# Four PSUM banks for maxima and projections and two for scores, in a four-layer kernel on eight cores

## The chip, the cores and the metric

The kernel runs on the 8 cores of one Trainium2 chip, in one launch. The metric is device time in microseconds of the slowest core. The cores don't exchange data; two of them share a batch element.

## The reference

Four blocks follow each other, each with a residual and a layer norm: an attention with low-rank projections and rotary positions (16 heads of 64), a mixture of 8 experts, a causal attention with a polynomial in place of the softmax, and a chain of quantised linear layers. The change touches the first one, on x of 4 x 1024 x 128 in float32:

```python
h = (x - mu) * jax.lax.rsqrt(var + LN_EPS) * ln_scale + ln_bias
c_q = h @ w_down_q.T
c_kv = h @ w_down_kv.T
q = (c_q @ w_up_q.T).reshape(b, s, H, DH).transpose(0, 2, 1, 3)
k = (c_kv @ w_up_k.T).reshape(b, s, H, DH).transpose(0, 2, 1, 3)
v = (c_kv @ w_up_v.T).reshape(b, s, H, DH).transpose(0, 2, 1, 3)
q = _apply_rope_subspace(q, DR)
k = _apply_rope_subspace(k, DR)
scores = jnp.einsum('bhqd,bhkd->bhqk', q, k) * scale
attn = jax.nn.softmax(scores, axis=-1)
out = jnp.einsum('bhqk,bhkd->bhqd', attn, v)
out = out.transpose(0, 2, 1, 3).reshape(b, s, H * DH)
out = out @ w_out.T + residual
```

## The kernel before

The eight banks of PSUM are used in the latent attention as four tensors: `ps_s` (scores, 3 banks), `ps_p` (maxima, projections and the turned maxima, 3 banks), `ps_o` (weighted values, 1) and `ps_x` (sums and the output projection, 1). A bank holds 128 x 512 float32.

The 16 heads are worked in 8 pairs, one pair in a step; steps are numbered n = 0 to 7, with a step -1 ahead of them. A step has 16 units (`UNITS`): 2 chunks of 512 queries by 8 tiles of 128 keys. In a unit PE makes the scores of both heads (L865 and L866: two matmuls into one bank, the product of the high and low parts, then the rest and the query's maximum with a minus sign), ACT takes the exponential of each (L687) into `probs`, POOL adds the exponentials up (L613), and after each odd unit PE weighs the values of two earlier units with them (L874). Score number i uses bank i modulo `BANKS` and waits until the exponential of score i - `BANKS` is done (L858).

In the same step PE makes, for the pair of the next step, the raw products whose maximum over the keys is wanted (32 of them, L905), and DVE reduces each from its bank (L759). When all 32 are reduced, DVE takes the larger of the two chunks (L791), PE turns the result (L947), DVE copies it out (L778), and SP places it as the extra row that the scores of the next step need. PE also projects q and k of the pair after next (L848 and L849, four banks a step in steps 0 to 5), ACT copies each out (L638), and DVE rotates them: products with sine and cosine and a sum (L710, L715, L725), a rounding on ACT (L650), and the remainder on DVE (L730).

The order on each engine is written by hand. A step has 48 slots, three a unit; the class `Step` gives for each slot how many maxima PE and DVE work there, at which slots PE projects and turns, where DVE has its rotation parts, and ahead of which unit ACT copies and rounds. DVE works these in order: in a slot first the maxima, then the rest. All uses of `ps_p` take its banks in turn; the function `bank_uses` walks the slots and gives each use its bank and the number of its earlier uses, and each use waits until the one before it in its bank has been read (`prep_read`).

Steps 1 to 6 leave the first slots and the last seven without maxima; step 0 has none in its first 15 slots, and step 7 none at all. Steps 6 and 7 project and rotate nothing.

The maxima of the first pair are made otherwise, in step -1: a product with the difference of the two halves of the keys (two banks, `diff_bank`), of which ACT takes the positive part (L645), and a product with the second half (L939, in turn through `half_bank`: a bank of `ps_s`, `ps_o`, `ps_x`); DVE adds both and reduces (L767). A second half product waits for the maximum that last read its bank (L934).

Ahead of that, `project_inputs` turns the normed input through `turn_bank`, and `late_tensor` makes values and the product of value and output weights (`last_bank`, copied to `g_all` by ACT).

Of the kernel before, what the change touches and what calls it, by code (L numbers as in the profile page):

```python
# [19 lines left out]
ACT = mybir.ActivationFunctionType  # L20
# [7 lines left out]
P = 128  # L28
# [4 lines left out]
QC = 512  # L33
NQC = S // QC
CT = QC // P
H, DH = 16, 64
# [147 lines left out]
def project_inputs(nc, ctx, t, d):  # L184
# [16 lines left out]
    first_bank = [t.ps_s[:, c] for c in range(NQC)]  # L201
    last_bank = (t.ps_s[:, 2], t.ps_x[:])
    turn_bank = (t.ps_s[:, 2], t.ps_p[:, 2])
    c_bank = [[first_bank[c], (t.ps_o, t.ps_x)[c][:]] for c in range(NQC)]
# [85 lines left out]
    def late_tensor(pe):  # L290
# [11 lines left out]
        last.then_inc(t.late_done, 1)  # L302
        pe.wait_ge(vo_in, 16 * 3)
        for k in range(PAIRS):
            for h in range(2):
                head = 2 * k + h
                last = pe.matmul(last_bank[k // CT][h * DH:(h + 1) * DH, k % CT * D:(k % CT + 1) * D], wv[:, head],
                                 wo[head // PAIRS][:, head % PAIRS], start=True, stop=True, skip_group_check=True)
            if k % CT == CT - 1:
                last.then_inc(t.late_done, 1)  # L310
# [84 lines left out]

BANKS = 3
AHEAD = 3
# [23 lines left out]
def latent_attention(nc, ctx, t, d):  # L421
# [32 lines left out]
    probs, prob_sum, ps_s, ps_p, ps_o, ps_x = t.probs, t.prob_sum, t.ps_s, t.ps_p, t.ps_o, t.ps_x  # L454
# [5 lines left out]

    diff_bank, half_bank = (ps_s[:, 0], ps_s[:, 1]), (ps_s[:, 2], ps_o[:], ps_x[:])
    above = (probs[2][:, 0], probs[2][:, 1], probs[3][:, 0])
# [155 lines left out]
    def scalar(act):  # L618
# [55 lines left out]
        for n in range(PAIRS):  # L674
            step = Step(n)
            for u in range(UNITS):
# [7 lines left out]
                for h in range(2):  # L684
                    i = 2 * (UNITS * n + u) + h
                    act.wait_ge(qk_done, i + 1)
                    act.activation(probs[u % 4][:, h], ps_s[:, i % BANKS], ACT.Exp, scale=DH ** -0.5).then_inc(exp_done, 1)  # L687
                if u == 1 and n > 0:
# [146 lines left out]
    def tensor(pe):  # L835
# [15 lines left out]
        def scores(n, u, h):  # L851
            p, wide = n % 2, n % AHEAD
            c, k = divmod(u, TT)
            i = 2 * (UNITS * n + u) + h
            bank = i % BANKS
            if i >= BANKS:

                pe.wait_ge(exp_done, i - BANKS + 1)  # L858
            if u == 0:
# [982 lines left out]
def build(nc, d):  # L1842
    with ExitStack() as ctx:
        t = Bag()
# [8 lines left out]
        with ExitStack() as first:  # L1853
# [8 lines left out]
            bank = lambda n, s: first.enter_context(nc.psum_tensor(n, s, F32))  # L1862
            t.ps_s, t.ps_p = bank("ps_s", [P, BANKS, QC]), bank("ps_p", [P, BANKS, QC])
            t.ps_o, t.ps_x = bank("ps_o", [P, QC]), bank("ps_x", [P, QC])
# [95 lines left out]
```

## Time and profile before

| what | us |
|---|---|
| median of 3 runs (lowest, highest) | 609.12 (606.18, 609.92) |
| time of the profiled execution | 606.8 |
| span of its slowest core (core 4) | 605.0 |
| spans of the 8 cores | 600.5 to 605.0 |
| PE busy | 531.9 (88%) |
| DVE busy | 424.9 (70%) |
| POOL busy | 330.1 (55%) |
| ACT busy | 277.1 (46%) |

The span runs from the first to the last instruction of a core; the profiled execution's own time is 1.8 us more. Busy times are sums over the whole span and mix stages: the latent attention ends near 450 us, and POOL has next to nothing after that. In rows of the trace an operation has its line, output and inputs; buffer numbers are left out, so the banks of `ps_p` all read `ps_p`. What ended an engine's idle time stands in brackets, behind an arrow.

### The profile page before, as it was taken

The page shows a single profiled execution, that of the slowest core. Times are in us where ns is not written, and L with a number is a line of the kernel's source. Part 1 is how long each engine was busy: PE and PEld are TensorE (multiplying, and loading weights), DVE is VectorE, ACT ScalarE, POOL GpSimd, SP SyncE. Part 2 cuts the span into 40 slices and gives each one's busy share as a digit, 9 for nine tenths or more (in the row PEclk, how much of TensorE's full clock was granted, in tenths as well). Part 3 has the DMA queues.
Part 4 walks back from the last instruction along what each step waited for, and adds up shares of the span by engine and source line. Part 5 has one row for each costly group of instructions (what it writes and reads, how often), then busy time and mean ns, then how long its engine had stood idle before and what let it go on. Part 6 is the DMA issues. An engine that isn't in the chain of part 4 may idle for free. (4 is left out here: it accounts for less than half of the span.)

```text
span 605.0 us, 6924 instructions; the slowest of 8 cores (600.5 to 605.0 us)
## 1 busy us (share of the span) xinstructions
PE 531.9 (88%) x2306; PEld 282.0 (47%) x2306; DVE 424.9 (70%) x814; ACT 277.1 (46%) x462; POOL 330.1 (55%) x158
## 2 busy tenths in 40 slices
PE   3686897998899899899989989999988997999985
PEld 1453443454355355444535535554444554444553
DVE  3867669569758948966965986662277577887576
ACT  3554542544345444544534534535443115888420
POOL 6600865876777987887797798787903100000000
PEclk9857998999899999999999999999998799999999
DMA  7192912632431441451251232000000000000000
GB/s 222 55 222 93 211 70 69 151 115 69 106 113 57 118 106 70 104 121 69 70 140 70 70 91 50 1 1 1 0 2 0 1 2 0 1 1 2 2 0 17
DMA packets 15957, 40.27 MB, mean 67 GB/s; under 512 B 3617, under 2 KB 6049, under 8 KB 15922
## 3 DMA queue, kind: packets, MB, share of 16 engines
q1 hardware_dynamic: 15922, 39.83, 25.3%
q8 instruction: 18, 0.29, 0.2%
q14 instruction: 17, 0.14, 0.1%
HBM read 6.20 MB, written 0.26 MB: 11 GB/s over the span
## 5 line engine op out<-in xcount | busy, mean ns | idle before, releaser
L613 POOL TENSOR_TENSOR prob_sum<-prob_sum,probs 128x1024 f32<-128x1024 f32 x92 | 239.6, 2604 | 50.1 <-ACT probs L687 42.8
L687 ACT ACTIVATE probs<-ps_s 128x512 f32<-128x512 f32 x256 | 143.7, 599 | 130.0 <-PE ps_s L866 125.5
L759 DVE TENSOR_REDUCE maxima<-ps_p 128x1 f32<-128x512 f32 x224 | 144.6, 680 | 77.6 <-PE ps_p L905 77.5
L874 PE MATMUL ps_o<-probs,v_tm 128*64 128x512 f32 x512 | 126.3, 615 | 0.0
L865 PE MATMUL ps_s<-q_hi_twice,k_hi_lo 128*128 128x512 f32 x256 | 109.2, 426 | 4.6 <-DMA q_lo_shift<-shift_fm 3.1
L905 PE MATMUL ps_p<-k_hi_lo,q_hi_twice 128*128 128x512 f32 x224 | 91.8, 428 | 20.3 <-DVE maxima L759 18.8
L866 PE MATMUL ps_s<-q_lo_shift,k_hi_one 128*128 128x512 f32 x256 | 102.0, 399 | 0.0
L905 PEld LDWEIGHTS ps_p<-k_hi_lo,q_hi_twice 128*128 128x128 f32 x224 | 42.1, 188 | 69.3 <-DVE maxima L759 35.2
L613 POOL TENSOR_TENSOR prob_sum<-probs 128x1024 f32<-128x1024 f32 x16 | 38.8, 2424 | 61.8 <-ACT probs L687 61.5
L1737 POOL TENSOR_TENSOR rest_fm<-h_fm_e,x_fm 128x256 f32<-128x256 f32 x2 | 1.4, 726 | 119.8 <-DVE h_fm_e L1766 119.8
L865 PEld LDWEIGHTS ps_s<-q_hi_twice,k_hi_lo 128*128 128x128 f32 x256 | 48.7, 190 | 38.0 <-issue 20.7
L874 PEld LDWEIGHTS ps_o<-probs,v_tm 128*64 128x64 f32 x512 | 31.6, 138 | 62.8 <-issue 37.4
L1481 ACT ACTIVATE a<-banks,square_shift 128x1024 f32<-128x1024 f32 (+3 forms) x64 | 48.2, 794 | 12.9 <-PE banks L1602 12.3
L866 PEld LDWEIGHTS ps_s<-q_lo_shift,k_hi_one 128*128 128x128 f32 x256 | 49.0, 191 | 10.6 <-issue 1.7
L1602 PE MATMUL banks<-q_rows,k_rows 128*128 128x512 f32 (+3 forms) x128 | 36.0, 379 | 2.7 <-DVE q_rows L1518 1.5
L638 ACT COPY rot<-ps_p 128x512 f32<-128x512 f32 x32 | 18.8, 593 | 35.5 <-PE ps_p L849 30.8
L1602 PEld LDWEIGHTS banks<-q_rows,k_rows 128*128 128x128 f32 x128 | 19.3, 188 | 26.6 <-ACT a L1481 15.8
L650 ACT CAST swapped<-rot 128x1024 fp32r<-128x1024 f32 x14 | 14.6, 1046 | 36.4 <-DVE rot L725 36.4
L730 DVE TENSOR_TENSOR rot<-rot,swapped 128x1024 fp32r<-128x1024 f32 x14 | 27.6, 1980 | 1.1 <-ACT swapped L650 1.1
L715 DVE TENSOR_TENSOR rot<-rot,cos 128x1024 f32<-128x1024 f32 x14 | 25.5, 1820 | 0.0
L710 DVE TENSOR_TENSOR swapped<-swapped,sin 128x1024 f32<-128x1024 f32 x16 | 25.0, 1561 | 0.0
L1613 PE MATMUL banks<-a,vx 128*32 128x512 f32 (+3 forms) x256 | 23.7, 444 | 0.2 <-DVE a L1560 0.2
(274 smaller groups left out, 633.5 us busy)
## 6 DMA issues: line engine op xcount, KB each, us to landing
swapped<-rot SPq DMA_DIRECT2D x30, 256.0 KB, 2.4
q_hi_twice<-swapped SPq DMA_DIRECT2D x28, 256.0 KB, 4.0
k_hi_lo<-rot SPq DMA_DIRECT2D x16, 256.0 KB, 3.7
q_lo_shift<-rot SPq DMA_DIRECT2D x16, 256.0 KB, 4.6
k_hi_lo<-swapped SPq DMA_DIRECT2D x14, 256.0 KB, 3.7
k_hi_one<-swapped SPq DMA_DIRECT2D x14, 256.0 KB, 5.3
q_hi_twice<-q_hi_twice SPq DMA_DIRECT2D x4, 256.0 KB, 4.1
x_tm<-in_x SPq DMA_DIRECT2D x2, 256.0 KB, 3.6
```

Of the source, the lines that this page charges most:

```text
L613: pool.tensor_tensor(prob_sum[c][:], first[:], probs[u % 4][:], ALU.add).then_inc(added, 1)
L687: act.activation(probs[u % 4][:, h], ps_s[:, i % BANKS], ACT.Exp, scale=DH ** -0.5).then_inc(exp_done, 1)
L710: dve.tensor_tensor(swapped[o][:], swapped[o][:], t.sin[:], ALU.mult).then_inc(sin_done, 1)
L715: dve.tensor_tensor(rot[o][:], rot[o][:], t.cos[:], ALU.mult).then_inc(cos_done, 1)
L730: dve.tensor_tensor(rot[o][:].bitcast(F32R), rot[o][:], high, ALU.subtract).then_inc(lo_done, 1)
L759: dve.tensor_reduce(maxima[:, c, j:j + 1], ps_p[:, bank], AX.X, ALU.max).then_inc(prep_read[bank], 1)
L865: pe.matmul(ps_s[:, bank], k_hi_lo[wide][h][:, keys], q_hi_twice[wide][h][:, q], start=True, stop=False)
L866: pe.matmul(ps_s[:, bank], k_hi_one[p][h][:, keys], q_lo_shift[p][h][:, q], start=False, stop=True).then_inc(qk_done, 1)
L874: last = pe.matmul(ps_o[own[h], :], t.v_tm[:, k], probs[u % 4][:, h], start=(k == 0), stop=(k == TT - 1))
L905: pe.matmul(ps_p[:, bank], q_hi_twice[wide][h][:, k * P:(k + 1) * P], k_hi_lo[wide][h][:, c * QC:(c + 1) * QC], start=True, stop=True).the ...
L1481: act.activation(a[half % len(a)][:, :, off:], ps_s[r][:, :, off:], ACT.Square, bias=shift[:], scale=0.25).then_inc(squared, 1)
L1602: last = pe.matmul(ps_s[r][:, h, off:], k_rows[g % 2][:, k * P:(k + 1) * P], q_rows[g % 2][2 * r + h][:, off:], start=True, stop=True)
```

## The change

`ps_p` gets four banks and `ps_s` two. `BANKS` goes on to mean those of `ps_p`, and the scores use `SCORE_BANKS`. What lay in the third bank of `ps_s` moves: the turned input and half of `g_all` to the fourth bank of `ps_p`, with a wait until the fourth projection has been copied out of it; and the second half products of the first maxima use the two banks `ps_o` and `ps_x` alone.

```diff
-    last_bank = (t.ps_s[:, 2], t.ps_x[:])
-    turn_bank = (t.ps_s[:, 2], t.ps_p[:, 2])
+    last_bank = (t.ps_p[:, 3], t.ps_x[:])
+    turn_bank = (t.ps_p[:, 3], t.ps_p[:, 2])
@@ late_tensor
         pe.wait_ge(vo_in, 16 * 3)
+        pe.wait_ge(t.prep_read[3], 1)
@@
-BANKS = 3
+BANKS, SCORE_BANKS = 4, 2
@@ latent_attention
-    diff_bank, half_bank = (ps_s[:, 0], ps_s[:, 1]), (ps_s[:, 2], ps_o[:], ps_x[:])
+    diff_bank, half_bank = (ps_s[:, 0], ps_s[:, 1]), (ps_o[:], ps_x[:])
@@ latent_attention, scalar
-                    act.activation(probs[u % 4][:, h], ps_s[:, i % BANKS], ACT.Exp, scale=DH ** -0.5).then_inc(exp_done, 1)
+                    act.activation(probs[u % 4][:, h], ps_s[:, i % SCORE_BANKS], ACT.Exp, scale=DH ** -0.5).then_inc(exp_done, 1)
@@ latent_attention, tensor, scores
-            bank = i % BANKS
-            if i >= BANKS:
+            bank = i % SCORE_BANKS
+            if i >= SCORE_BANKS:
 
-                pe.wait_ge(exp_done, i - BANKS + 1)
+                pe.wait_ge(exp_done, i - SCORE_BANKS + 1)
@@ build
-            t.ps_s, t.ps_p = bank("ps_s", [P, BANKS, QC]), bank("ps_p", [P, BANKS, QC])
+            t.ps_s, t.ps_p = bank("ps_s", [P, SCORE_BANKS, QC]), bank("ps_p", [P, BANKS, QC])
```

No instruction is added or taken away on any engine but for waits, and none changes its place; lines below 304 stand one lower in the changed kernel.

PE in a middle step, units 4 and 5, before. L905 are maxima, L848 and L849 a projection, L865 and L866 a score; `b_prep_read1` is the semaphore that says that bank 1 of `ps_p` has been read:

```order
L905 MATMUL ps_p<-k_hi_lo,q_hi_twice 128x512 [waits b_prep_read1]
L905 MATMUL ps_p<-k_hi_lo,q_hi_twice 128x512 [waits b_prep_read2]
L848 MATMUL ps_p<-c_parts,w_hi 128x512 [waits b_prep_read0]
L849 MATMUL ps_p<-c_parts,w_lo 128x512
L865 MATMUL ps_s<-q_hi_twice,k_hi_lo 128x512 [waits b_exp_done]
L866 MATMUL ps_s<-q_lo_shift,k_hi_one 128x512
L905 MATMUL ps_p<-k_hi_lo,q_hi_twice 128x512 [waits b_prep_read1]
L848 MATMUL ps_p<-c_parts,w_hi 128x512 [waits b_prep_read2]
```

The same place now, one line number higher:

```order
L906 MATMUL ps_p<-k_hi_lo,q_hi_twice 128x512 [waits b_prep_read1]
L906 MATMUL ps_p<-k_hi_lo,q_hi_twice 128x512 [waits b_prep_read2]
L849 MATMUL ps_p<-c_parts,w_hi 128x512 [waits b_prep_read3]
L850 MATMUL ps_p<-c_parts,w_lo 128x512
L866 MATMUL ps_s<-q_hi_twice,k_hi_lo 128x512 [waits b_exp_done]
L867 MATMUL ps_s<-q_lo_shift,k_hi_one 128x512
L906 MATMUL ps_p<-k_hi_lo,q_hi_twice 128x512 [waits b_prep_read0]
L849 MATMUL ps_p<-c_parts,w_hi 128x512 [waits b_prep_read1]
```

The last maximum here waited for the bank of the first one above (bank 1); now it waits for bank 0, which a projection ahead of these rows has used. The first maximum's bank is now the last projection's. The score's wait reads the same, but counts one exponential more.

PE near the end of the first maxima (step -1), before. L929 is a product with the difference, `x2` two of them; L939 a product with the second half, L947 the turn:

```order
L929 MATMUL ps_s<-k_hi_lo,q_hi_twice 128x512 [waits b_above_done] x2
L939 MATMUL ps_s<-k_hi_lo,q_hi_twice 128x512 [waits b_first_done]
L939 MATMUL ps_o<-k_hi_lo,q_hi_twice 128x512 [waits b_first_done]
L848 MATMUL ps_p<-c_parts,w_hi 128x512 [waits b_prep_read1]
L849 MATMUL ps_p<-c_parts,w_lo 128x512
L929 MATMUL ps_s<-k_hi_lo,q_hi_twice 128x512 [waits b_above_done] x2
L939 MATMUL ps_x<-k_hi_lo,q_hi_twice 128x512 [waits b_first_done]
L939 MATMUL ps_s<-k_hi_lo,q_hi_twice 128x512 [waits b_first_done]
L947 MATMUL ps_p<-ident,shift_tm 16x128 [waits b_prep_read2,b_first_done]
```

And now:

```order
L930 MATMUL ps_s<-k_hi_lo,q_hi_twice 128x512 [waits b_above_done] x2
L940 MATMUL ps_o<-k_hi_lo,q_hi_twice 128x512 [waits b_first_done]
L940 MATMUL ps_x<-k_hi_lo,q_hi_twice 128x512 [waits b_first_done]
L849 MATMUL ps_p<-c_parts,w_hi 128x512 [waits b_prep_read3]
L850 MATMUL ps_p<-c_parts,w_lo 128x512
L930 MATMUL ps_s<-k_hi_lo,q_hi_twice 128x512 [waits b_above_done] x2
L940 MATMUL ps_o<-k_hi_lo,q_hi_twice 128x512 [waits b_first_done]
L940 MATMUL ps_x<-k_hi_lo,q_hi_twice 128x512 [waits b_first_done]
L948 MATMUL ps_p<-ident,shift_tm 16x128 [waits b_prep_read0,b_first_done]
```

The second half products (L939, now L940) alternate between `ps_o` and `ps_x`, so each waits for the maximum two before it, where it was three.

## Rows read from the trace of the kernel before

**Rows 1.** Groups of instructions: engine, tiles, count; busy us, mean ns; idle before, releasers.

```profile
L687 ACT ACTIVATE probs<-ps_s 128x512 f32<-128x512 f32 x256 | 143.7, 599 | 130.0 <-PE ps_s L866 125.5 <-POOL prob_sum L613 3.3
L865 PE MATMUL ps_s<-q_hi_twice,k_hi_lo 128*128 128x512 f32 x256 | 109.2, 426 | 4.6 <-DMA q_lo_shift<-shift_fm 3.1 <-ACT probs L687 1.6
L905 PE MATMUL ps_p<-k_hi_lo,q_hi_twice 128*128 128x512 f32 x224 | 91.8, 428 | 20.3 <-DVE maxima L759 18.8 <-issue 1.4
```

**Rows 2.** Stretches (step 4's part, 4, 7): length, busy PE PEld DVE ACT POOL, clock.

```profile
282.30:308.20 25.90, 23.69 (x93) 11.92 (x91) 25.83 (x31) 12.34 (x21) 21.36 (x9) 1.00 0.29 71
...
259.30:308.70 49.40, 45.92 (x182) 23.60 (x183) 37.98 (x50) 22.92 (x40) 40.51 (x17) 1.00 0.34 91
...
401.00:442.40 41.40, 41.40 (x169) 18.86 (x167) 15.71 (x17) 20.18 (x38) 32.29 (x15) 1.00 0.00 1
```

**Rows 3.** Timeline of PE in step 4: start, duration, instruction, idle before.

```profile
278.14 0.50 PE L905 MATMUL ps_p<-k_hi_lo,q_hi_twice 128*128 128x512 f32 x1 [0.69 <-DVE maxima L759]
278.74 0.50 PE L848 MATMUL ps_p<-c_parts,w_hi 128*128 128x512 f32 x1
...
301.26 0.50 PE L905 MATMUL ps_p<-k_hi_lo,q_hi_twice 128*128 128x512 f32 x1 [0.46 <-DVE maxima L759]
...
304.09 0.50 PE L905 MATMUL ps_p<-k_hi_lo,q_hi_twice 128*128 128x512 f32 x1 [1.12 <-DVE maxima L759]
...
308.67 0.28 PE L947 MATMUL ps_p<-ident,shift_tm 128*16 128x128 f32 x1 [1.09 <-DVE shift_tm L791]
```

**Rows 4.** Timeline of DVE in step 4, two of its rows.

```profile
277.43 1.94 DVE L759 TENSOR_REDUCE maxima<-ps_p 128x1 f32<-128x512 f32 x3
282.26 1.39 DVE L759 TENSOR_REDUCE maxima<-ps_p 128x1 f32<-128x512 f32 x2 [2.89 <-PE ps_p L905]
```

**Rows 5.** Timeline of ACT and PE, first burst of step 4.

```profile
264.01 2.35 ACT L687 ACTIVATE probs<-ps_s 128x512 f32<-128x512 f32 x4 [2.76 <-PE ps_s L866]
...
264.42 0.40 PE L865 MATMUL ps_s<-q_hi_twice,k_hi_lo 128*128 128x512 f32 x1
```

**Rows 6.** Timeline of ACT and PE, a burst with maxima, step 6.

```profile
395.24 1.09 ACT L687 ACTIVATE probs<-ps_s 128x512 f32<-128x512 f32 x2 [3.33 <-PE ps_s L866]
...
395.89 0.39 PE L865 MATMUL ps_s<-q_hi_twice,k_hi_lo 128*128 128x512 f32 x1
```

**Rows 7.** Timeline of ACT and PE, first two bursts of step 7.

```profile
407.24 2.06 ACT L687 ACTIVATE probs<-ps_s 128x512 f32<-128x512 f32 x4 [4.31 <-PE ps_s L866]
412.86 1.64 ACT L687 ACTIVATE probs<-ps_s 128x512 f32<-128x512 f32 x3 [0.99 <-PE ps_s L866]
...
407.42 0.39 PE L865 MATMUL ps_s<-q_hi_twice,k_hi_lo 128*128 128x512 f32 x1
407.89 0.50 PE L865 MATMUL ps_s<-q_hi_twice,k_hi_lo 128*128 128x512 f32 x1
413.13 0.39 PE L865 MATMUL ps_s<-q_hi_twice,k_hi_lo 128*128 128x512 f32 x1
```

**Rows 8.** Timeline of PE and DVE: steps 1 and 6, step 0, first maxima.

```profile
125.76 0.50 PE L848 MATMUL ps_p<-c_parts,w_hi 128*128 128x512 f32 x1 [1.16 <-DVE maxima L759]
397.67 0.49 PE L905 MATMUL ps_p<-k_hi_lo,q_hi_twice 128*128 128x512 f32 x1 [0.48 <-DVE maxima L759]
...
95.94 0.69 DVE L759 TENSOR_REDUCE maxima<-ps_p 128x1 f32<-128x512 f32 x1 [0.45 <-PE ps_p L905]
...
49.17 0.39 PE L939 MATMUL ps_o<-k_hi_lo,q_hi_twice 128*128 128x512 f32 x1
...
48.81 0.69 DVE L767 CUSTOM_DVE_ANT_0 probs<-ps_x,probs 128x512 f32<-128x512 f32 x1
```

**Rows 9.** PE's timeline, step 1; then one stretch (as rows 2) on core 0, 4.

```profile
140.25 0.50 PE L905 MATMUL ps_p<-k_hi_lo,q_hi_twice 128*128 128x512 f32 x1 [1.78 <-DVE maxima L759]
...
142.20:145.40 3.20, 3.20 (x10) 0.94 (x7) 1.56 (x3) 0.57 (x2) 2.57 (x1) 0.53 0.00 0
...
142.20:145.40 3.20, 3.20 (x15) 1.94 (x12) 3.15 (x5) 2.04 (x4) 2.56 (x1) 1.00 0.00 0
```

## The prediction

> **What bounds the kernel now.** I read first the grouped instructions, for the two rings of banks that the change resizes; then the busy time by stretch, for which engine is full where; then PE, DVE and ACT in order of time through one middle step of the latent attention, its last step, and the ends of the others.
>
> The groups give the prize and the risk. PE stood still 18.8 us before maxima (L905) because DVE had not read a bank of `ps_p`; before scores (L865) it waited only 1.6 us for an exponential [rows 1]. Three score banks are thus nearly free of waits, three `ps_p` banks are not. But those 18.8 us are an upper limit, not a gain: they count only where DVE is not full itself.
>
> The stretches decide that. Steps 2 to 5 are alike and take 49.4 us from turn to turn (the turn is the transpose at L947 that ends a set of maxima). From 282.3 to 308.2 us, over half of step 4, DVE is busy 25.83 of 25.90 us [rows 2]: maxima, rotation products and the reciprocal in one unbroken row, in a fixed order. It begins with a maximum for which DVE had waited 2.89 us on PE [rows 4], and ends with the maxima that the turn needs. In between PE waits 0.46, 1.12 and 1.09 us [rows 3], but the turn comes when DVE is through, however many banks lie between. Only the 23.5 us outside are paced by PE, with one bank wait: 0.69 us at 278.14 [rows 3]. In the last step (401.0 to 442.4) PE is busy 41.40 of 41.40 us and DVE 15.71 [rows 2]: it has no maxima, so the fourth bank has no use there, and whatever PE loses is lost in full.
>
> **The change part by part.**
>
> *Fourth bank, steps 2 to 5.* At 278.14 a maximum waits for the bank used three places earlier, by the first of three maxima that DVE reads from 277.43 on, after its reciprocal [rows 3, 4]. Four places earlier stands a projection, long copied out by ACT. The 0.69 us go; next is the last projection (278.74), which then needs that same first read: 0.62 us (1.94 less two spacings, a third each) after 277.43, so 278.05, and 0.24 later for the reason of the next paragraph, with 0.05 for the signal: about 278.35 for 278.74. Step 2, 3, 4 and 5 each keep 0.39, that loss already taken off: 4 x 0.39 = 1.6 us saved. Bounds: 4 x 0.69 = 2.8 saved if nothing follows; 4 x 0.24 = 1.0 lost if another release keeps PE where it is. I take 1.6, since the next release can be read off.
>
> *Two score banks, middle steps.* PE gives scores in bursts of four (two units of two heads), then weighs. The third of a burst now needs the first exponential, the fourth the second. In the first burst of a step one maximum stands between the first and the third: the third starts at 264.42, while the first of four exponentials began at 264.01 and runs 0.60 us (599 ns, rows 1): ready at 264.66 with the signal, 0.24 late [rows 5]. Where two maxima or more stand between, the third comes just when that exponential is over: 395.89 against 395.24 + 0.60 + 0.05 [rows 6]. So each middle step pays 0.24, not more; later delays fall into DVE's full stretch. That the rotation's rounding on ACT holds up two exponentials per step makes PE wait there too, but for DVE, on whose sums the rounding hangs.
>
> *Two score banks, last step.* Nothing stands between the scores. The first of four exponentials starts at 407.24 and ends at 407.84; the fourth score, which waits for it today, starts at 407.89 [rows 7], which is the 0.05 of the signal. With two banks the third waits for it: 407.89 for 407.42, 0.47 late. The four take 2.06 us, so the spacing is (2.06 - 0.60) / 3 = 0.49; the second ends at 408.33 and the fourth score starts at 408.38 for 407.89: 0.49. Eight bursts: four are plain (4 x 0.49). Three have sums or an output projection inside, which cover one of the two waits; of these, 413.13 becomes 412.86 + 0.60 + 0.05 = 413.51, 0.38 late [rows 7]; 3 x 0.38. In the last the projection stands between second and third: nothing. Sum 1.96 + 1.14 = 3.1 us lost. Bounds 2.5 (some bursts covered by a unit's weighing) and 3.9 (8 x 0.49).
>
> *Steps 0, 1 and 6.* Step 1 opens with a plain burst (+0.49), then its projection no longer waits 1.16 at 125.76 [rows 8], for which the bank of four uses back had been read: 0.67 saved. In the second half of step 0 DVE is full too, but for 0.45 us at 95.94, where it starved because PE had been held at a bank before [rows 8]: with a fourth, 0.45 saved. Step 6 has no rotation and is PE's: the wait of 0.48 at 397.67 [rows 8] goes, its first burst costs 0.24, and its last, without maxima, about 0.4: 0.2 lost. Bounds for the three together: 2.1 saved (the 1.16, 0.45 and 0.48 with nothing against them), 1.1 lost (the three bursts alone).
>
> *First maxima.* The second half has two banks for three. A half product then waits for the maximum two before it. Mostly that is over; at the close the product that starts at 49.17 needs the DVE operation that starts at 48.81 and takes 0.69 [rows 8]: 0.3 late. DVE works there back to back, so I put 0.2 on the first turn; bounds 0 and 0.6 (two such waits).
>
> *Prologue.* The turned input, and half of `g_all`, move from `ps_s` bank 2 to `ps_p` bank 3. The new wait before `g_all` asks for ACT's copy of the fourth projection, which lies ahead of PE's transposes and values; they cover it; queued behind it on PE are those products and the first maxima. The fourth projection loses a wait that costs nothing today. Zero; if the cover went, one 0.6 us copy.
>
> Sum: -1.6 + 3.1 - 0.67 - 0.45 + 0.2 + 0.2 = +0.8 us. The profiled execution took 606.8 us (span 605.0), so 607.6; it lies 2.3 us under the median of 609.12, which I add: **609.9 us**.
>
> **The rivals.**
>
> *All bank waits go.* If DVE's full stretch were only a queue that PE fills too late, the 18.8 us [rows 1] and the turn's waits of 1.09 in four steps would vanish: 609.1 - 18.8 - 4.4 + 3.1 + 0.2 = 589 us. Against it stands 25.83 of 25.90. For it: only that DVE idles elsewhere in the step. Chance 0.07 that enough of it comes true to save 1%.
>
> *Slower: the clock falls at the turn.* With a fourth bank PE runs ahead through the full stretch, and its waits there, 0.46 + 1.12 + 1.09 = 2.67 us spread over 8 us, are gathered: before the turn 1.09, and the 1.12 of 304.09 less some 0.4 that a score then waits for its exponential, make an estimated 1.8 us in one piece. In step 1 one wait of 1.78 us left core 4 at the full 2.4 GHz, while after the same wait core 0 was granted 0.53, that is 1.2 GHz for nearly all of 3.2 us [rows 9]: 0.47 x 3.2 = 1.5 us of work lost, and behind the turn PE sets the pace. It decides from the point at which the gathered wait drops the clock in every one of the four steps. Four times: 609.9 + 6.0 = 616 us. Against it: today's 1.12 and 1.09 in one step drop nothing, and the piece is estimated, not seen. Chance 0.11. The Trainium skill, *TensorE: Matmul & The Clock Gate*, section "A second HAM failure mode: psum-queue depth-cycling", says that cycling through PSUM banks each iteration can leave micro-idles that make the clock swing between its levels. By that rule the last step's bursts too would fall to 1.2 GHz; the trace agrees after the long wait on a bank in step 1 and shows nothing of the kind in the middle steps, so I leave it to this rival.
>
> *Slower: every burst pays.* If exponentials were not over in the dense bursts, all 64 would lose about 0.49: 31 us, 641 us. Rows 6 speak against it with a margin of zero, which is thin, but half of these bursts lie under DVE's full stretch. Chance 0.03 of half of it or so.
>
> **How the numbers follow.** A measurement of this kernel can tell about 1% (6.1 us) from no change. The forecast, a loss in the last step that about cancels gains in the others, has 0.79; its own range, from the bounds (-2.8 + 2.5 - 2.1 + 0 = -2.4 and 1.0 + 3.9 + 1.1 + 0.6 = 6.6) is 606.7 to 615.7. The runs of before lie 3.7 us apart, so I open it downwards, to 604.5, and up to one full set of clock drops, 616. Faster by over 1%: 0.07, the first rival. Slower: 0.11 + 0.03 = 0.14. Within: 0.79.
>
> **What would show it.** Right: in the last step, the third score of a plain burst starts 0.05 us after the first exponential ends, and that step takes about 3 us more; steps 2 to 5 take about 49.0 us from turn to turn, and DVE is still full from the seventh unit to the turn, with PE's wait before the turn near 1.8 us. The waits on maxima shrink to less than half while the time stays. Wrong: steps 2 to 5 shorten by over 1 us, so DVE's row had gaps; or granted clocks of 0.5 after the turns, so the second rival; or waits for exponentials of about 0.5 in the bursts that have maxima, so the third.

## The result and the profile after

| kernel | median, us | lowest, highest | runs |
|---|---|---|---|
| before, beside it on the same chip | 609.11 | 606.18, 609.92 | 4 |
| changed | 615.68 | 614.68, 616.07 | 4 |

The ratio is 1.0111, with a 95% interval of 1.0085 to 1.0137: slower by 6.6 us. That lies within the predicted range of 604.5 to 616.0, but 5.8 us from the predicted 609.9, and a little on the other side of the 1% up to which a difference of this kernel was to count as none (the interval reaches to both sides of it). Further down, ratios leave out runs in which the cores of a whole die took some per cent longer at a lower clock (they come with every kernel here), so they can't be worked out from the medians; a core that is not so is called undisturbed.

The changed kernel, span and mean granted clock of each core:

```profile
core 0: 607.6 us, clock 0.954
core 1: 614.1 us, clock 0.945
core 2: 608.2 us, clock 0.951
core 3: 606.2 us, clock 0.963
core 4: 612.3 us, clock 0.943
core 5: 605.8 us, clock 0.963
core 6: 608.8 us, clock 0.951
core 7: 614.1 us, clock 0.943
```

The cores fall into three groups: 1, 4 and 7 at 612 to 614 us, 3 and 5 near 606, the rest between. The clock goes with them. The cores do the same work, so the question is what the slow three lose.

The groups of instructions on the slowest core, to be held against [rows 1]:

```profile
L688 ACT ACTIVATE probs<-ps_s 128x512 f32<-128x512 f32 x256 | 146.5, 597 | 136.3 <-PE ps_s L867 130.3 <-POOL prob_sum L614 5.0
...
L866 PE MATMUL ps_s<-q_hi_twice,k_hi_lo 128*128 128x512 f32 x256 | 115.9, 453 | 13.9 <-ACT probs L688 10.5 <-DMA q_lo_shift<-shift_fm 3.0
...
L906 PE MATMUL ps_p<-k_hi_lo,q_hi_twice 128*128 128x512 f32 x224 | 88.8, 418 | 4.7 <-DVE maxima L760 4.6
```

The change did what it says: PE's waits on maxima fell from 18.8 to 4.6 us, and its waits on exponentials rose from 1.6 to 10.5. The net is 5.3 us less waiting in these two groups, in a kernel that became 6.6 us slower. So the sums don't tell where the time went; the steps do. From turn to turn (the start of L947, now L948; the last step runs to the first product with the finished output), with the wait of PE ahead of the turns that end steps 2 to 5:

| us | step 2 | step 3 | step 4 | step 5 | step 6 | step 7 | wait |
|---|---|---|---|---|---|---|---|
| before, core 4 (others alike from step 3 on) | 49.36 | 49.37 | 49.36 | 49.35 | 42.97 | 41.38 | 1.09 |
| changed, cores 1, 4, 7 | 50.9 | 51.0 | 51.0 | 51.0 | 43.1 | 45.3 | 1.81 |
| changed, cores 3, 5 | 51.0 | 49.4 | 49.4 | 49.4 | 43.1 | 45.3 | 1.81 |
| changed, cores 0, 2, 6 | 50.0 to 50.8 | 49.4 | 49.4 | 51.0 | 44.7 | 45.3 | 1.82 |

Two losses stand out: 1.6 us in some steps of some cores, and 3.9 us in the last step of every core. The 1.6 us come in the step behind a turn: behind the turns that end steps 2 to 5, 15 times of 32 (four turns on eight cores). Step 2 loses 0.8 to 1.0 us in the same way, on every core but core 0: behind the turn that ends step 1, where PE now waits 3.0 us for 0 to 0.8 before.

**The 1.6 us.** PE in order of time on core 4 of the changed kernel, at the turn that ends step 4:

```profile
313.52 0.28 PE L948 MATMUL ps_p<-ident,shift_tm 128*16 128x128 f32 x1 [1.81 <-DVE shift_tm L792]
...
313.87 0.58 PE L867 MATMUL ps_s<-q_lo_shift,k_hi_one 128*128 128x512 f32 x1
314.24 0.63 PE L866 MATMUL ps_s<-q_hi_twice,k_hi_lo 128*128 128x512 f32 x1
```

The stretch behind it on core 4 (length, busy PE, PEld, DVE, ACT, POOL, then the granted clock):

```profile
313.50:316.80 3.30, 3.28 (x7) 1.60 (x7) 1.95 (x2) 1.19 (x2) 3.16 (x2) 0.56 0.26 84
```

PE at the same place on core 5:

```profile
311.23 0.28 PE L948 MATMUL ps_p<-ident,shift_tm 128*16 128x128 f32 x1 [1.80 <-DVE shift_tm L792]
...
311.81 0.40 PE L866 MATMUL ps_s<-q_hi_twice,k_hi_lo 128*128 128x512 f32 x1
```

And the stretch behind that turn on core 5:

```profile
311.20:314.50 3.30, 3.27 (x13) 1.55 (x15) 2.56 (x3) 1.09 (x2) 3.16 (x2) 1.00 0.25 84
```

Both cores wait 1.8 us for the turned maxima. Behind the wait core 4 is granted 0.56, close to half, which is 1.2 GHz: a matmul takes 0.63 us for 0.40, and 7 fit into 3.3 us for 13. Core 5 keeps the full 2.4 GHz. By the clock the loss is 0.44 of 3.30, 1.45 us; by the steps it is 51.04 - 49.42 = 1.62.

**The 3.9 us.** The second burst of the last step of the changed kernel, PE and ACT in order of time on core 5:

```profile
409.63 0.50 PE L866 MATMUL ps_s<-q_hi_twice,k_hi_lo 128*128 128x512 f32 x1
...
410.49 1.09 ACT L688 ACTIVATE probs<-ps_s 128x512 f32<-128x512 f32 x2 [4.32 <-PE ps_s L867]
411.13 0.50 PE L866 MATMUL ps_s<-q_hi_twice,k_hi_lo 128*128 128x512 f32 x1 [0.31 <-ACT probs L688]
...
412.28 1.94 PE L875 MATMUL ps_o<-probs,v_tm 128*64 128x512 f32 x8
```

The first score and the weighing of the same burst in the kernel before, PE on core 4:

```profile
406.39 0.50 PE L865 MATMUL ps_s<-q_hi_twice,k_hi_lo 128*128 128x512 f32 x1
...
408.56 1.94 PE L874 MATMUL ps_o<-probs,v_tm 128*64 128x512 f32 x8
```

The first exponential of the changed kernel runs to 410.49 + 0.60 = 411.09, and the third score starts 0.04 later, 1.50 us after the first; before it came 1.03 after it (406.39 and the 407.42 of [rows 7]). The whole burst, from the first score to the weighing, is 0.48 us longer (2.65 for 2.17). The step is PE's alone, so such losses add up: 3.9 us.

### The profile page after: what moved, and what is told of

It reads as the page before. It is cut to its first block and busy times, and to the rows that moved or that the text cites. A ratio compares the mean times of both kernels' runs of the same rounds, so it can differ in the third digit from the quotient of the medians.

```text
span 614.1 us, 6925 instructions; the slowest of 8 cores (605.8 to 614.1 us)
## 1 busy us (share of the span) xinstructions
PE 541.7 (88%) x2306; PEld 282.8 (46%) x2306; DVE 426.6 (69%) x814; ACT 280.2 (46%) x462; POOL 332.6 (54%) x158
## 5 line engine op out<-in xcount | busy, mean ns | idle before, releaser
L614 POOL TENSOR_TENSOR prob_sum<-prob_sum,probs 128x1024 f32<-128x1024 f32 x92 | 242.8, 2639 | 46.0 <-ACT probs L688 38.8
L688 ACT ACTIVATE probs<-ps_s 128x512 f32<-128x512 f32 x256 | 146.5, 597 | 136.3 <-PE ps_s L867 130.3
L866 PE MATMUL ps_s<-q_hi_twice,k_hi_lo 128*128 128x512 f32 x256 | 115.9, 453 | 13.9 <-ACT probs L688 10.5
L867 PE MATMUL ps_s<-q_lo_shift,k_hi_one 128*128 128x512 f32 x256 | 104.8, 409 | 0.0
L906 PE MATMUL ps_p<-k_hi_lo,q_hi_twice 128*128 128x512 f32 x224 | 88.8, 418 | 4.7 <-DVE maxima L760 4.6
L866 PEld LDWEIGHTS ps_s<-q_hi_twice,k_hi_lo 128*128 128x128 f32 x256 | 49.7, 194 | 62.3 <-ACT probs L688 32.0
L906 PEld LDWEIGHTS ps_p<-k_hi_lo,q_hi_twice 128*128 128x128 f32 x224 | 42.1, 188 | 45.3 <-issue 27.8
L867 PEld LDWEIGHTS ps_s<-q_lo_shift,k_hi_one 128*128 128x128 f32 x256 | 50.4, 197 | 8.6 <-issue 1.6
L726 DVE TENSOR_TENSOR rot<-rot,swapped 128x1024 f32<-128x1024 f32 x14 | 23.9, 1706 | 0.2
```

Of the source, the lines that this page charges most:

```text
L614: pool.tensor_tensor(prob_sum[c][:], first[:], probs[u % 4][:], ALU.add).then_inc(added, 1)
L688: act.activation(probs[u % 4][:, h], ps_s[:, i % SCORE_BANKS], ACT.Exp, scale=DH ** -0.5).then_inc(exp_done, 1)
L866: pe.matmul(ps_s[:, bank], k_hi_lo[wide][h][:, keys], q_hi_twice[wide][h][:, q], start=True, stop=False)
L867: pe.matmul(ps_s[:, bank], k_hi_one[p][h][:, keys], q_lo_shift[p][h][:, q], start=False, stop=True).then_inc(qk_done, 1)
L906: pe.matmul(ps_p[:, bank], q_hi_twice[wide][h][:, k * P:(k + 1) * P], k_hi_lo[wide][h][:, c * QC:(c + 1) * QC], start=True, stop=True).the ...
```

## The experiments

The theory of the first runs: the loss is two things that add, the clock that falls behind the gathered wait (the second rival), and the exponential's latency in the bursts without maxima. Its rivals: that the clock only happens to fall there, and that two score banks hold back the middle steps by themselves, whatever the clock does. Each expectation says what its theories give; theories A and B, from run 8 on, are those of its expectation. Idle matmuls, where a kernel has them, write into a free bank of `ps_p`, and nothing reads what they write.

**Run 1: three banks for the scores of the last step alone.** `ps_p` bank 3 is idle there. Of the edit, the part that picks a score's bank and how many scores back its wait looks; scores and exponentials call it:

```diff
+    last_ring = (ps_s[:, 0], ps_s[:, 1], ps_p[:, 3])
+
+    def score_bank(n, i):
+        j = i - 2 * UNITS * (PAIRS - 1)
+        if j < 0:
+            return ps_s[:, i % SCORE_BANKS], SCORE_BANKS
+        return last_ring[j % 3], (2, 2, 0)[j] if j < 3 else 3
```

> The changed kernel, but in the last step the scores go round three banks: the two of ps_s and the fourth of ps_p, which has no maxima there. Theory (the last step loses because the third and fourth score of a burst wait for exponentials): the last step, from the last turn to the turned y, falls from 45.3 us to 41.4 us, as before the change, and the time by the same 4 us, 615.7 to about 611.7. Rival (POOL's sums or ACT pace the last step once PE has only small slack): the step stays above 43.5 us and the time above 614. Steps 2 to 5 as in the changed kernel under both: 51.0 us on the slowest cores.

Measured: 611.92 us, ratio 1.0045 (1.0015 to 1.0075); last step 41.84 on every core for 45.3 (41.4 was expected), and steps with a falling clock as in the changed kernel, here on four cores of eight. The second burst of that step, PE on core 0 in order of time:

```profile
410.07 0.50 PE L873 MATMUL ps_s<-q_hi_twice,k_hi_lo 128*128 128x512 f32 x1
...
411.10 0.40 PE L873 MATMUL ps_p<-q_hi_twice,k_hi_lo 128*128 128x512 f32 x1
...
412.24 1.94 PE L882 MATMUL ps_o<-probs,v_tm 128*64 128x512 f32 x8
```

The third score is back at 1.03 us after the first. So 3.46 us of the 3.94 were the third bank; the 0.48 that stay are the last burst of step 6, of which the third and fourth score lie behind the last turn and still have two banks.

**Run 2: the gathered wait filled.** Six idle matmuls ahead of the wait of the turns that end steps 2 to 5.

```diff
-            else:
+            bank = free_bank("turn", m)
+            if m > 0:
+                if m - 1 in (2, 3, 4, 5):
+                    wide = (m - 1) % AHEAD
+                    keep_warm(pe, ps_p[:, bank], k_hi_lo[wide][0][:, 0:P], q_hi_twice[wide][0][:, 0:QC], 6)
                 pe.wait_ge(max_done, m)
-            bank = free_bank("turn", m)
```

> The changed kernel, with six idle matmuls of 0.23 us on PE just ahead of its wait for the turn in steps 2 to 5, into the bank that the turn takes next; they fill 1.4 of the 1.8 us that PE waits there. Theory (the 1.6 us that steps 2 to 5 lose on cores 1, 4 and 7 is the clock at 1.2 GHz behind that one wait): all eight cores take 49.4 us in steps 3 to 5, no granted clock of 0.5 stands between 200 and 430 us, and the time falls by about 6 us to 609.5, more or less 2 for the later stages. Rival (the clock falls for the many short waits for exponentials, wherever they are): the drops stay, 51.0 us a step and 615 us.

Measured: ratio 1.0019 (0.9981 to 1.0056); steps 3 to 5 take 49.4 us on all eight cores (49.36 to 49.44). PE on core 4 at the turn that ends step 4 (L103 are the idle matmuls, L951 the turn):

```profile
307.34 1.55 PE L103 MATMUL ps_p<-q_hi_twice,k_hi_lo 128*128 128x512 f32 x6
309.32 0.28 PE L951 MATMUL ps_p<-ident,shift_tm 128*16 128x128 f32 x1 [0.43 <-DVE shift_tm L792]
```

The stretch behind this turn on core 4, columns as above:

```profile
309.30:312.60 3.30, 3.28 (x13) 1.55 (x15) 2.58 (x3) 1.09 (x2) 3.16 (x2) 1.00 0.25 83
```

Work that does nothing but keep PE busy buys 1.6 us a step: PE's turn comes no earlier, only at the full clock. That the clock only happens to fall there is out: behind these turns it falls on none of the eight cores, here and in every later run that fills them, for 15 times of 32 in the changed kernel and 11 in run 1. Step 2 stays at 50.7 to 51.2 on undisturbed cores, behind a wait of 3.1 us at the turn that ends step 1, which was not filled.

**Run 3: both.** The edits of runs 1 and 2.

> The changed kernel with three score banks in the last step and the idle matmuls ahead of the turn. Theory: the two losses are separate and all there is, so 615.7 - 4 - 6 = about 605.5 us, faster than the kernel before (609.1), whose first steps also lose a little to the clock. Rival (either of the two repairs only moves the loss): 609 to 612 us.

Measured: 613.11 us, ratio 0.9983 (0.9936 to 1.0031); steps 3 to 5 49.4, last step 41.84. Both repairs hold side by side in the steps. In the time the loss against the kernel before is gone as far as this interval tells; that the kernel would become faster, as expected, it doesn't show: 605.5 us would have been a ratio of 0.994, and the interval reaches from there into the rival's 609 to 612.

**Run 4: two score banks alone.** Three banks for `ps_p`, and the eighth bank takes over what had lain in the third score bank, so every engine's order is that of before (the line that sets up `ps_q`, a bank of its own, is left out here).

```diff
-BANKS, SCORE_BANKS = 4, 2
+BANKS, SCORE_BANKS = 3, 2
-    last_bank = (t.ps_p[:, 3], t.ps_x[:])
-    turn_bank = (t.ps_p[:, 3], t.ps_p[:, 2])
+    last_bank = (t.ps_q[:], t.ps_x[:])
+    turn_bank = (t.ps_q[:], t.ps_p[:, 2])
-        pe.wait_ge(t.prep_read[3], 1)
-    diff_bank, half_bank = (ps_s[:, 0], ps_s[:, 1]), (ps_o[:], ps_x[:])
+    diff_bank, half_bank = (ps_s[:, 0], ps_s[:, 1]), (t.ps_q[:], ps_o[:], ps_x[:])
```

> The kernel before with the score ring alone cut to two banks: ps_p keeps three, and the freed bank takes the turned input, half of g_all and the third place of the first maxima, so those are undone. Theory (the fourth bank saves 0.6 us in a middle step, which the first bursts of the step eat up; the gathered wait before the turn comes from the fourth bank): the last step takes 45.3 us as in the changed kernel; steps 2 to 5 take 49.9 us, PE waits about 1.1 us before the turn and is left at full clock; time about 615. Rival (the drops come with the score ring): steps 2 to 5 take 51 us or more on some cores, time 619 or more; or, if the fourth bank is worth nothing at all in these steps, 49.4 us and about 613.

Measured: 622.6 us, ratio 1.0176 (1.0122 to 1.023), the worst of all, where about 615 was expected. Steps 3 to 5 take 49.8 to 49.9 on every core, step 6 43.7, the last 45.3, as the theory had them; what comes on top lies mostly in step 0 (57.8 to 58.7 on undisturbed cores, 54.8 to 56.8 before), and its cause was not looked for. PE in order of time through step 4 on core 4: the third scores of its first two bursts, a wait for a bank, and the turns at both ends:

```profile
263.81 0.28 PE L947 MATMUL ps_p<-ident,shift_tm 128*16 128x128 f32 x1 [1.09 <-DVE shift_tm L791]
...
269.17 0.50 PE L865 MATMUL ps_s<-q_hi_twice,k_hi_lo 128*128 128x512 f32 x1
...
274.36 0.50 PE L865 MATMUL ps_s<-q_hi_twice,k_hi_lo 128*128 128x512 f32 x1
...
283.13 0.50 PE L905 MATMUL ps_p<-k_hi_lo,q_hi_twice 128*128 128x512 f32 x1 [0.65 <-DVE maxima L759]
...
313.66 0.28 PE L947 MATMUL ps_p<-ident,shift_tm 128*16 128x128 f32 x1 [1.09 <-DVE shift_tm L791]
```

The wait of 0.65 ahead of the maximum at 283.13 is the 0.69 of [rows 3], untouched, but it comes 0.49 later behind the turn (19.32 for 18.83), and so does the next turn: 49.85 for 49.36. That is the price of the score ring alone in a step; the fourth bank gives back 0.45 of it (49.41 in the changed kernel where no clock falls). With the wait ahead of the turn at 1.09 no clock falls in steps 3 to 5. So the gathered wait came with the fourth bank, not with the score ring.

**Run 5: run 3 with the turn that ends step 1 filled too** (ten idle matmuls there).

> As e3_both, with ten idle matmuls (2.3 us) also ahead of the turn at the end of step 1, where PE waits 3.0 us in every kernel with the fourth bank. Theory (that wait too drops the clock, behind it): step 2 falls from 50.8 to 50.0 us on all undisturbed cores, with no granted clock of 0.5 in it; the time falls by 0.8 us against e3_both. Rival (step 2 is longer for other reasons, such as its first projection): step 2 stays at 50.8.

Measured: ratio 1.0015 (0.9981 to 1.005); step 2 takes 50.0 on undisturbed cores for the 50.8 to 51.2 of run 3. The step gains what it should; the time doesn't show it.

**Run 6: run 5 with one maximum moved from slot 40 to slot 1, in steps 2 to 6.** The turn comes when DVE is through, and a fourth bank lets PE run ahead; so DVE starts its row earlier.

```diff
-            self.maxima = [0] * 2 + [1, 1, 1, 1, 0] * 7 + [1, 1, 1, 1] + [0] * 7
+            self.maxima = [0, 1] + [1, 1, 1, 1, 0] * 7 + [1, 1, 1] + [0] * 8
```

> As e5, and in steps 2 to 6 one maximum moves from slot 40 to slot 1, so that the first burst of a step has two maxima between its first and third score. Theory (the first bursts of a step eat the fourth bank's 0.45 us, because only one maximum stands there; and DVE's full stretch has no gap): PE reaches the full stretch earlier by 0.36 less the maximum's own 0.23, and the stretch is one maximum (0.6 us) shorter, so steps 3 to 5 take 48.7 us for 49.4, step 6 42.9 for 43.1; together about 3 us less than e5. Rival (DVE's stretch is only a queue that PE paces): no more than 0.2 us a step.

Measured: 608.6 us, ratio 0.9954 (0.9913 to 0.9995): below both kernels. Steps 3 to 5 48.8, step 6 42.85, last step 41.84, no clock falls behind these turns, and behind the idle matmuls PE waits at most 0.10 us there.

**Run 7: that one line alone, in the kernel before.**

> The kernel before the change with the same maximum moved to slot 1, no other edit. It tells the scores' part of e6 from DVE's: with three score banks the first burst has no wait to lose. Theory: steps 2 to 5 take 0.6 less DVE and 0.23 more PE, so 49.0 us for 49.36, step 6 unchanged at 43.0; time 1.5 us less than before. Rival: no change, 49.36, as the maxima that stay in the stretch wait for PE.

Measured: 615.88 us, ratio 1.0079 (1.0046 to 1.0112): slower, where 1.5 us less was expected, though where no clock falls steps 3 to 5 take 49.0 for 49.36 and step 6 42.25 for 42.98 (step 6 was expected to stay: a miss). Three turns on core 4 in PE's order of time:

```profile
209.01 0.28 PE L947 MATMUL ps_p<-ident,shift_tm 128*16 128x128 f32 x1 [2.12 <-DVE shift_tm L791]
...
258.00 0.28 PE L947 MATMUL ps_p<-ident,shift_tm 128*16 128x128 f32 x1 [2.12 <-DVE shift_tm L791]
...
308.64 0.28 PE L947 MATMUL ps_p<-ident,shift_tm 128*16 128x128 f32 x1 [2.12 <-DVE shift_tm L791]
```

The stretches behind them, columns as above:

```profile
209.00:212.30 3.30, 3.29 (x13) 1.54 (x15) 2.97 (x3) 1.09 (x2) 3.16 (x2) 1.00 0.47 123
258.00:261.30 3.30, 3.30 (x9) 1.58 (x11) 2.77 (x3) 1.14 (x2) 3.16 (x2) 0.63 0.47 123
308.60:311.90 3.30, 3.26 (x13) 1.55 (x15) 2.95 (x3) 1.09 (x2) 3.16 (x2) 1.00 0.47 124
```

One core, one wait of 2.12 us, three times: the clock falls once, and that step takes 50.64 us for 49.0. (It falls once more behind the turn that ends step 5, where step 6 takes 43.84; over all cores it falls 17 times of 32.) The clock's loss needs no fourth bank, then: a wait gathered ahead of the turn in another way brings it too. This also settles another rival. In the changed kernel a score waits 1.24 to 1.29 us for its exponential some 6.5 us ahead of the turn; in run 7 it doesn't, and the clock falls, while in runs 2 and 6 that wait is still there, the one at the turn is filled, and the clock stays.

**Runs 8 and 9: does the change buy anything?** Run 8 is run 7 with seven idle matmuls ahead of the turns that end steps 2 to 5, banks as before (its edit is that of run 2 with another count); run 9 is run 6 again on the same chip.

```diff
+                keep_warm(pe, ps_p[:, bank], k_hi_lo[wide][0][:, 0:P], q_hi_twice[wide][0][:, 0:QC], {2: 7, 3: 7, 4: 7, 5: 7}.get(m - 1, 0))
                 pe.wait_ge(max_done, m)
```

> The kernel before, three score banks and three banks for maxima, with the maxima of steps 2 to 6 one unit earlier (as in the seventh run) and seven idle matmuls ahead of the waits of the turns that end steps 2 to 5; what they write is not used. Theory A (the fourth bank's own worth is only what the steps between turns showed, some 0.2 us a step, and the two score banks cost 0.5 in the last step even when mended): steps 3 to 5 take 49.0 us on every core, with no granted clock near 0.5 behind the turns; step 6 takes 42.25 and the last 41.36; steps 3 to 7 together 230.6 us, for 230.9 in the sixth run: the time is that of the ninth run within 0.3%, and about 0.995 of the kernel before. Theory B (the fourth bank is what makes the earlier maxima pay): steps 3 to 5 stay at 49.3 or more, and the time is over 0.5% above that of the ninth run.

> The kernel of the sixth run again, on the same chip as the eighth: four banks and two, three banks for the scores of the last step, idle matmuls ahead of the turns of steps 1 to 5, maxima one unit earlier. Both theories: steps 3 to 5 take 48.8 us, step 6 42.85, the last 41.84, and the time is 0.993 to 0.998 of the kernel before. Theory A has it within 0.3% of the eighth run, theory B over 0.5% below it.

Measured, run 8: 611.33 us, ratio 0.9983 (0.9948 to 1.0018); steps 3 to 5 49.0 on every core, step 6 42.25, last 41.35, steps 3 to 7 together 230.6 us. Run 9: 611.01 us, ratio 0.9896 (0.9857 to 0.9936), below the 0.993 to 0.998 that both theories had for it; 48.8, 42.86 and 41.84, together 231.1. The steps came out as theory A had them, the time didn't: run 9 lies below run 8 by more than the 0.3% that A allowed.

**Runs 10 and 11: is it the steps ahead?** In run 8 PE waits 2.44 us ahead of the turn that ends step 0 on most cores, and step 1 takes 52.2 to 55.6. Run 10 fills that turn too (`0: 7`), run 11 is run 6 a third time.

> The eighth run's kernel (three banks and three) with seven idle matmuls also ahead of the turn that ends step 0, where the eighth had a wait of 2.44 us, and behind it step 1 took 52.2 on some cores and 55.5 on others; what they write is not used. Theory A (from step 3 on the change gives nothing, and the advantage of the ninth run over the eighth lay in clock drops ahead of that, so it is not the banks'): step 1 takes 52.2 to 52.5 on nearly every core, steps 3 to 5 49.0, step 6 42.25, the last 41.35, and the time is 0.988 to 0.997 of the kernel before and within 0.4% of the eleventh run. Theory B (the fourth bank is worth something ahead of step 3): step 1 and step 2 together stay over 1.5 us longer than in the eleventh run also on cores without a drop, and the time is over 0.5% above the eleventh's.

> The ninth run's kernel again (four banks and two), on the same chip as the tenth. Both theories: steps 3 to 5 take 48.8, step 6 42.85, the last 41.84; step 1 52.4 on cores where no clock falls; 0.989 to 0.996 of the kernel before. Theory A has it within 0.4% of the tenth run, theory B over 0.5% below it.

Measured, run 10: 612.21 us, ratio 1.0005 (0.9968 to 1.0042); step 1 came to 52.3 on three cores alone (4, 5, 7), and on 0, 1 and 6 a clock falls elsewhere in it and it takes 54.3. Run 11: 609.0 us, ratio 0.9929 (0.989 to 0.9967). Neither theory came out whole. The times stay apart by 0.8%, as B had it; but on cores where no clock falls the steps are equal, which B had not: steps 1 and 2 take 52.27 + 49.54 = 101.8 us in run 10 (mean of cores 4, 5, 7) and 52.39 + 49.41 = 101.8 in run 11 (cores 1, 6, 7). What differs in the traces is how often a clock falls elsewhere, in steps 0 and 1 and in the stages behind the attention. One such place is a stretch of 30 us in run 10, on core 0:

```profile
470.00:500.00 30.00, 29.11 (x114) 16.38 (x114) 18.97 (x66) 6.04 (x10) 3.69 (x9) 0.85 0.00 1
```

The same stretch of run 10 on core 1:

```profile
470.00:500.00 30.00, 27.39 (x127) 16.33 (x127) 22.68 (x73) 5.28 (x11) 1.36 (x4) 1.00 0.00 1
```

From the finished output to the end core 0 took 162.6 us and core 1 158.4. In every kernel here these stages take one of a few lengths, about 157, 158, 159.5, 161 and 162.6, though their code is the same in all. Why the cores of the three-and-three kernels draw the long ones more often was not settled.

The slowest core, which sets the time, hides a part of it. Over all cores of the runs that the ratios count, the median span is 601.4 us in run 8 and 602.0 in run 10, for 604.6 in the kernel before beside them, and 599.0 and 599.2 in runs 9 and 11. So the kernel with the old banks, mended, did gain about 3 us on its middle core, and the time doesn't show it; what else lies between the two mended kernels, some 2.5 us, lies outside steps 3 to 7, and no run takes it apart.

## Why the prediction came out as it did

That 615.68 us lies inside the range is owed to its upper end, which had been opened to the second rival's time of 616; the forecast itself, gains and losses that about cancel, did not come. On core 4, profiled before and after, the difference of 7.3 us in span divides so:

| term | predicted | measured |
|---|---|---|
| first maxima (first turn) | +0.2 | +0.35 |
| step 0 | -0.45 | +0.13 |
| step 1 | -0.67 | -0.47 |
| steps 2 to 5 | -1.6 | +6.53 |
| step 6, last step (from the last turn on) | +0.2, +3.1 | +0.11, +3.92 |
| all behind | 0 | -3.3 |

**The step that failed** is the fourth bank's gain in steps 2 to 5, 4 x 0.39 = 1.6 us saved. It failed twice. First, the fourth bank there keeps nothing: on cores without a falling clock a step takes 49.41 for 49.36. Run 4 takes it apart: the score ring costs 0.49 where the prediction had 0.24, and the bank gives 0.45 where it had 0.63 (the 0.39, with that 0.24 already taken off). The 0.24 itself was right for one score. PE and ACT of the changed kernel in order of time, step 4 on core 5, where no clock falls (turn at 261.82):

```profile
266.53 1.09 ACT L688 ACTIVATE probs<-ps_s 128x512 f32<-128x512 f32 x2 [2.77 <-PE ps_s L867]
...
267.18 0.51 PE L866 MATMUL ps_s<-q_hi_twice,k_hi_lo 128*128 128x512 f32 x1
267.52 0.40 PE L867 MATMUL ps_s<-q_lo_shift,k_hi_one 128*128 128x512 f32 x1
...
267.99 0.39 PE L866 MATMUL ps_s<-q_hi_twice,k_hi_lo 128*128 128x512 f32 x1
268.22 0.39 PE L867 MATMUL ps_s<-q_lo_shift,k_hi_one 128*128 128x512 f32 x1
...
272.38 0.50 PE L866 MATMUL ps_s<-q_hi_twice,k_hi_lo 128*128 128x512 f32 x1
272.71 0.39 PE L867 MATMUL ps_s<-q_lo_shift,k_hi_one 128*128 128x512 f32 x1
...
281.15 0.50 PE L849 MATMUL ps_p<-c_parts,w_hi 128*128 128x512 f32 x1 [0.41 <-DVE maxima L760]
```

Three of these places in the kernel before, PE on core 4 (turn at 259.31): the fourth score of the first burst, and the third of the second burst with its second matmul:

```profile
265.11 0.39 PE L865 MATMUL ps_s<-q_hi_twice,k_hi_lo 128*128 128x512 f32 x1
...
269.49 0.40 PE L865 MATMUL ps_s<-q_hi_twice,k_hi_lo 128*128 128x512 f32 x1
269.73 0.39 PE L866 MATMUL ps_s<-q_lo_shift,k_hi_one 128*128 128x512 f32 x1
```

DVE in the same step of the changed kernel, core 5:

```profile
280.44 1.85 DVE L760 TENSOR_REDUCE maxima<-ps_p 128x1 f32<-128x512 f32 x3
284.67 1.39 DVE L760 TENSOR_REDUCE maxima<-ps_p 128x1 f32<-128x512 f32 x2 [2.38 <-PE ps_p L906]
```

The third score starts 5.36 us behind the turn, where [rows 5] had 5.11 (264.42, turn at 259.31): the predicted 0.24. But after the wait the score's second matmul comes 0.34 later, and 0.23 in the next score; so 0.37 is lost with the fourth (6.17 for 5.80). The second burst has two maxima between its first and third score, a case that the prediction held to be free "with a margin of zero". It adds the rest: its third score comes 0.38 late (10.56 for 10.18), no later than what stands ahead of it, but its second matmul 0.47 (10.89 for 10.42), because that again keeps 0.33 away for 0.24. DVE reads PE's sums, so its three maxima slide too (18.62 behind the turn for 18.12 with [rows 4]), and the projection that waits for the first of them starts at 19.33 for 19.43: 0.10 early, not 0.39. DVE's full row starts 22.85 behind the turn for 22.95, and runs 26.56 us to the turn for 26.41.

Second, and far larger, the clock. The gathered wait was estimated at 1.8 us and measured at 1.80 to 1.82; its price was put at 1.5 us a step and came at 1.6. That the rival's 616 us and the measured 615.68 meet is in part luck: on the slowest cores three of its four turns dropped the clock, the fourth drop (step 2) came behind the wait of 3.0 us at the turn that ends step 1, which it did not have, and its sum kept gains that failed. A part of the 1.8 came otherwise too: the score that was to wait some 0.4 waits 1.24 to 1.29.

What was wrong was the rival's chance, 0.11. It rested on "today's 1.12 and 1.09 in one step drop nothing", which run 4 bears out for 1.09 and which tells nothing of 1.8; the rows that told something of 1.8, step 1 on core 0 and core 4 [rows 9], showed the clock falling on one core of two. The same trace had six cores more. Behind their waits of 1.76 to 1.79 us at this place the clock fell on four (2, 3, 5 and 6, granted 0.70 to 0.73) and stayed on two (1 and 7). The 3.3 us behind the wait on core 2, columns as in the stretches above:

```profile
140.30:143.60 3.30, 3.29 (x10) 1.36 (x12) 3.30 (x5) 0.60 (x1) 1.61 (x1) 0.70 0.00 0
```

So five cores of eight had lost their full clock for a time behind a wait of this length in the kernel before. With four such steps and a time set by the slowest core, this was to be read as likely, not as unlikely.

**The last step** was read rightly and mis-sized. Its four plain bursts lost 0.47 or 0.48 each, for 0.49. The three bursts with sums or an output projection inside, put at 0.38 because those cover a wait, lost 0.49, 0.50 and 0.57; the last lost nothing, as predicted. That is 3.46 us for 3.1. Another 0.48 (predicted about 0.4) is step 6's last burst.

**The other terms.** Step 6, without that burst, was to save 0.2 and lost 0.11. Run 4, at 43.7 for 42.98, has the score ring alone at 0.7 there, where one burst at 0.24 was counted: as in the middle steps, more than one burst pays. Steps 0 and 1 gained 0.3 for 1.1; in these steps the clock falls at other places on other cores, and so core 4 alone doesn't tell the terms apart. The last 3.3 us are not put down to the change, which has no code there: on core 4 these stages took 162.6 us before and 159.4 after, two of the lengths that the cores of one execution differ by.

**The rivals.** "All bank waits go" is out: the waits on maxima fell by 14.2 us, and no middle step got shorter by it; DVE's row stayed full. The stretch of the changed kernel's step 4 on core 5 that answers the first of [rows 2]:

```profile
284.60:310.70 26.10, 23.53 (x94) 12.07 (x92) 25.95 (x31) 12.75 (x21) 21.85 (x9) 1.00 0.29 72
```

DVE is busy 25.95 of 26.10 us there. "Every burst pays" is out too: by run 4, all bursts of a middle step lose 0.49 together.

**The Trainium skill**, *TensorE: Matmul & The Clock Gate*, section "A second HAM failure mode: psum-queue depth-cycling", was weighed in the prediction. By its rule of micro-idles the last step should have swung most: PE now waits 0.2 to 0.3 us in nearly every burst there. It did not, on any of the eight cores; core 5 over that step:

```profile
403.80:449.00 45.20, 43.06 (x168) 18.28 (x166) 14.40 (x17) 20.97 (x38) 32.91 (x15) 1.00 0.00 1
```

Busy 43.06 of 45.20 us, granted 1.00. In steps 2 to 7 the clock fell behind one long piece, not behind many short ones. The Trainium skill, *TensorE: Matmul & The Clock Gate*, section "Part 1: The HAM clock gate (the "warmup" mystery)", says that the gate runs on a rhythm of its own, which the start of a kernel doesn't reset. That would fit run 7, where one and the same wait drops the clock in one step and not in the next; no run here moved a wait against that rhythm, so it is not shown.

## What to carry over

A bank taken from one ring and given to another moves waits, and does not remove them: price both rings at the same place in a step, with what each delays on the engine behind. Where a faster engine gathers its small waits into one ahead of a fixed point, ask what TensorE's clock does behind it, and take even one core in two as a warning, because the slowest core sets the time; a few idle matmuls in the wait cost nothing and took it away. The best kernel of these, run 6, ran three times at 0.990 to 0.995 of the kernel before; but steps 3 to 7 are as short with the old banks (230.6 for 231.1 us), so what pays there is the earlier row of maxima and the filled waits, not the change. Why the slowest core of the old banks with both stayed at the time of before, though its middle core gained, is the part left open.

## What was not expected of the hardware

- The same wait of 1.80 to 1.82 us ahead of a turn left the clock at 1.00 on some cores and at about half on others, in one execution, and 2.12 us did both on one core. Waits of 0.41 to 0.55 and of 1.05 to 1.10 at this place dropped it on no core in steps 3 to 5.
- A score that starts after a wait keeps its second matmul 0.34 us away for 0.23: such a wait costs 0.11 us more than its length where nothing behind it takes that up, and one too short to be seen costs as much (the second burst above). The cause was not measured; a score right behind a weighing, with no wait, shows the same 0.34 (core 4 before, 3.85 and 4.19 us behind the turn at 259.31).
- The later stages, alike on every core, took from 156.7 to 162.6 us on the cores of one execution of the kernel before, a spread nearly as large as the change's effect. The granted clock goes with them on cores 0 and 1 of run 10; that it accounts for the whole spread is not shown.
